# Perceiver cross-attention on eight cores: three heads' maxima beside the context's values, low parts by GpSimd, 14 quads per head

**Profile.** How to read it: one execution, slowest core, us unless ns; L and a number is a source line. 1 busy time by engine, 2 the same in 40 slices (tenths; PEclk the granted TensorE clock), 3 DMA queues, 4 the chain that set the end, 5 groups by cost and what they waited for, 6 DMA issues and landing times. The chain is left out here.

```text
span 1789.5 us, 23804 instructions; the slowest of 8 cores (1773.5 to 1789.5 us)
## 1 busy us (share of the span) xinstructions
PE 1692.3 (95%) x8947; PEld 985.3 (55%) x8947; DVE 1160.1 (65%) x1203; ACT 970.8 (54%) x1578; POOL 810.8 (45%) x361
## 2 busy tenths in 40 slices
PE   6999979999999999999999999999798997799999
PEld 5777757775333333333333333333586655588887
DVE  5865615444777777777777777774543785677776
ACT  3433323333676666666666666667432553267665
POOL 0100000002999999998999999997500111100000
PEclk9999989998999999999999999999899999799999
DMA  8799979657634554543545443340175423299995
GB/s 263 236 260 260 312 190 246 177 170 171 149 90 104 121 120 112 120 95 85 125 111 128 113 111 88 96 102 28 53 257 179 118 59 110 108 316 327 329 328 188
DMA packets 171383, 293.17 MB, mean 164 GB/s; under 512 B 14146, under 2 KB 92866, under 8 KB 157890
## 3 DMA queue, kind: packets, MB, share of 16 engines
q1 hardware_dynamic: 171268, 291.65, 57.5%
HBM read 230.44 MB, written 61.16 MB: 163 GB/s over the span
## 5 line engine op out<-in xcount | busy, mean ns | idle before, releaser
L752 DVE CUSTOM_DVE_ANT_0 ps<-ps,xa_bias 128x2048 f32<-128x2048 f32 x256 | 588.6, 2299 | 251.8 <-PE ps L567 251.7
L740 POOL TENSOR_TENSOR xa_sums<-xa_p,xa_sums 128x1024 f32<-128x1024 f32 x294 | 700.3, 2382 | 76.0 <-ACT xa_p L719 40.0
L719 ACT ACTIVATE xa_p<-ps 128x512 f32<-128x512 f32 x1024 | 543.7, 599 | 264.7 <-PE ps L612 261.9
L628 PE MATMUL ps<-xa_p,xa_v 128*32 128x512 f32 x2048 | 381.0, 618 | 0.0
L630 PE MATMUL ps<-xa_p,xa_ones 128*32 128x512 f32 x704 | 376.5, 617 | 0.0
L612 PE MATMUL ps<-xa_q,xa_k 98*128 98x512 f32 x1024 | 349.9, 441 | 1.0 <-ACT xa_q L688 0.7
L612 PEld LDWEIGHTS ps<-xa_q,xa_k 98*128 98x128 f32 x1024 | 169.7, 192 | 274.9 <-ACT xa_p L719 216.4
L740 POOL TENSOR_TENSOR xa_sums<-xa_p 128x1024 f32<-128x1024 f32 x16 | 38.1, 2382 | 368.5 <-ACT xa_p L719 368.5
L567 PE MATMUL ps<-xa_km,xa_qm 32*128 32x512 f32 x1024 | 130.6, 499 | 18.5 <-DVE xa_mx L752 18.5
L1643 DVE TENSOR_TENSOR ex_w_lo<-m_parts,ex_w_hi 128x2048 fp32r<-128x2048 f32 x62 | 141.5, 2282 | 0.0
L649 PE MATMUL ps<-w_hi,xa_k 128*128 128x512 f32 x480 | 123.3, 400 | 12.9 <-DVE xa_k L773 12.9
(11 more groups left out here) (234 smaller groups left out, 2171.6 us busy)
## 6 DMA issues: line engine op xcount, KB each, us to landing
m_parts<-in_w_gate_up SPq DMA_DIRECT2D x64, 1024.0 KB, 7.7
xa_k<-scr_k SPq DMA_DIRECT2D x192, 256.0 KB
c_raw<-in_ctx SPq DMA_DIRECT2D x31, 1024.0 KB, 12.6
xa_km<-scr_k SPq DMA_DIRECT2D x64, 256.0 KB, 5.5
xa_v<-scr_v SPq DMA_DIRECT2D x32, 512.0 KB, 7.8
scr_k<-proj_khi SPq DMA_DIRECT2D x15, 1024.0 KB, 13.7
scr_k<-proj_klo SPq DMA_DIRECT2D x15, 1024.0 KB, 17.3
scr_v<-xa_p SPq DMA_DIRECT2D x15, 1024.0 KB, 6.5
```

The costliest lines, as they stand in the source:

```text
L628: nc.tensor.matmul(g["ps"][j * XD:(j + 1) * XD, O, :], m["v"][:, n % 2, tile, :], weights(n, tile), start=(group == 0), stop=(tile + 3 >= ...
L719: nc.scalar.activation(m["p"][:, pair % RING, tile % 2 * BANK:(tile % 2 + 1) * BANK], g["ps"][:, SCORES + slot_of["score", n, tile] % SBAN ...
L740: nc.gpsimd.tensor_tensor(mine, m["p"][:, pair % RING, :], mine if i > 1 else m["p"][:, (n * PAIRS + on_pool[n][0]) % RING, :], ALU.add).t ...
L752: nc.vector.tensor_tensor_reduce(out=products, in0=products, in1=m["bias"][:, c].rearrange("p r x -> p (r x)"), scale=1.0, scalar=-3.0e38, ...
```

**Old kernel.**

| | before |
| --- | --- |
| median of 3 runs, us | 1788.02 (1784.63 to 2016.99) |
| profiled execution, us | 1791.3 |
| its span on the slowest core, us | 1789.5 |
| PE, DVE, ACT, POOL busy, share of span | 95%, 65%, 54%, 45% |
| values stage, about 235 to 425 us: matmuls of a quad | 80, in 19 quads with a look |
| heads stage, 470 to 1180 us of it: matmuls of a quad | 864 in 710 us, granted clock 0.99 |

**Task.**

```python
# x: (2, 512, 512); ctx_1024: (2, 8192, 512); 16 heads of 32
def _L0_xattn_ref(q, k, v, attention_mask, Wq, bq, Wk, bk, Wv, bv, Wo, bo):
    qm = _split_heads(q @ Wq.T + bq)
    km = _split_heads(k @ Wk.T + bk)
    vm = _split_heads(v @ Wv.T + bv)
    scores = jnp.einsum('bnlh,bnph->bnlp', qm, km) / np.sqrt(HEAD_DIM)
    scores = jnp.where(attention_mask[:, None, None, :], scores, MASK_FILL)
    attn = jax.nn.softmax(scores, axis=-1)          # over 8192 context rows
    out = jnp.einsum('bnlp,bnph->bnlh', attn, vm)
    return out.transpose(0, 2, 1, 3).reshape(B, L, D_MODEL) @ Wo.T + bo

x = x + _L0_xattn_ref(_layernorm(x), ctx_1024, ctx_1024, mask, ...)
x = x + _L0_attn_ref(_layernorm(x), ...)            # self-attention, 16 heads of 64
x = x + _L0_ffn_ref(_layernorm(x), ...)             # 8 experts, capacity 2
```

**Modification.** 48 quads (three heads) are spread over the slots of the values stage instead of 19, and the heads stage has 14 places per head instead of 16, at tiles 9g+2 (ahead of the group that is due) and 9g+5 (behind it). GpSimd forms the low parts of the raw tiles instead of VectorE. The row of maxima has three buffers, `turn` moves from tile 54 to 58, and the loads of the quads' operands are issued at other points: those of heads 2 and 3 in the values stage, the others between the quarters of the keys.

```diff
--- before.py
+++ after.py
@@ -394,10 +394,10 @@
     GROUPS = -(-TILES // 3)
     LAG = 3
     BEFORE, BEHIND = 0, 1
-    MAXIMA_AT = [(1, BEFORE), (5, BEFORE), (8, BEHIND), (11, BEFORE), (14, BEHIND), (20, BEFORE), (23, BEHIND), (29, BEFORE),
-                 (32, BEHIND), (38, BEFORE), (41, BEFORE), (44, BEHIND), (50, BEFORE), (54, BEFORE), (57, BEFORE), (62, BEFORE)]
-    TURN_AT, OUT_AT, LAST_AT = (54, BEHIND), (10, BEFORE), (50, BEFORE)
-    BEGUN = sum(at > LAST_AT for at in MAXIMA_AT)
+    MAXIMA_AT = [(9 * g + at, place) for g in range(7) for at, place in ((2, BEFORE), (5, BEHIND))]
+    TURN_AT, OUT_AT = (58, BEHIND), (10, BEFORE)
+    AHEAD = 3
+    LEADING_AT = {-(-(n - AHEAD - 1) * QUADS * QUARTERS // len(MAXIMA_AT)): n for n in range(AHEAD + 1, XH)}
     SPLIT_AT = [24, 30, 36, 42]
 
     def denominator_tile(group):
@@ -422,10 +422,10 @@
 
         if at not in MAXIMA_AT:
             return []
-        count = QUADS + n * QUADS + BEGUN + MAXIMA_AT.index(at)
+        count = AHEAD * QUADS + n * len(MAXIMA_AT) + MAXIMA_AT.index(at)
         return [divmod(count, QUADS)] if count < XH * QUADS else []
 
-    before = [divmod(i, QUADS) for i in range(QUADS + BEGUN)]
+    before = [divmod(i, QUADS) for i in range(AHEAD * QUADS)]
 
     def beside(j, t):
 
@@ -467,7 +467,7 @@
         m = buffers(nc, ctx, "xa", k=([P, KRING, QLEN], F32R), km=([P, 2, WIDE, BANK], F32R), bias=([P, WIDE, 4, BANK], BF16),
                     v=([P, 2, TILES, XD], F32), q=([P, 2, S], F32R), qm=([P, 2, S], F32R),
                     p=([P, RING, 2 * BANK], F32), sums=([P, 2, 2 * BANK], F32), ones=([P, XD], F32),
-                    mx=([P, 2, QB, WIDE], F32), row=([P, QB, P], F32R), unit=([P, P], F32R), o=([P, S], F32), den=([P, 2, QB], F32))
+                    mx=([P, 2, QB, WIDE], F32), row=([P, 3, QB, P], F32R), unit=([P, P], F32R), o=([P, S], F32), den=([P, 2, QB], F32))
 
 
         hi, lo = (m["k"][:, 1:KRING].rearrange("p s c -> p (s c)")[:, i * CTX // 2:(i + 1) * CTX // 2].rearrange("p (b k c) -> p b k c", b=2, k=KT)
@@ -523,6 +523,9 @@
                 sp.wait_ge(s["vout"], (j + 1) * NC4)
                 sp.dma_start(scr["v"][j].rearrange("h p c -> p h c"),
                              formed[:, j % 2].rearrange("p h c e -> p h (c e)")).then_inc(v_stored[j % 2], 16)
+                if j in (6, 10):
+                    sp.wait_ge(s["found"], QUADS if j == 6 else 2 * QUADS)
+                    load_leading(2 if j == 6 else 3)
                 if j == VF - 3:
                     for stored in v_stored:
                         sp.wait_ge(stored, 16 * VT // 4)
@@ -536,15 +539,16 @@
             load_k(3)
             load_k(4)
             for n in range(XH):
-                if n + 2 < XH:
-                    sp.wait_ge(s["found"], (n + 1) * QUADS)
-                    load_leading(n + 2)
                 if n + 1 < XH:
                     if n > 0:
                         sp.wait_ge(s["pv"], n * GROUPS)
                     for half in range(2):
                         load_v(n + 1, half)
                 for q in range(1, QUARTERS + 1):
+                    if n * QUARTERS + q - 1 in LEADING_AT:
+                        of = LEADING_AT[n * QUARTERS + q - 1]
+                        sp.wait_ge(s["found"], (of - 1) * QUADS)
+                        load_leading(of)
                     quarter = n * QUARTERS + q + QUARTERS
                     if quarter < XH * QUARTERS:
                         sp.wait_ge(s["scored"], (quarter - KRING + 1) * (TILES // QUARTERS))
@@ -580,7 +584,7 @@
                 pe.wait_ge(s["maxed"], n + 1)
                 out = slot_bank("turn", n)
                 for qb in range(QB):
-                    last = nc.tensor.matmul(out[:, qb * P:(qb + 1) * P], m["row"][:, qb, :], m["unit"][:], start=True, stop=True)
+                    last = nc.tensor.matmul(out[:, qb * P:(qb + 1) * P], m["row"][:, n % 3, qb, :], m["unit"][:], start=True, stop=True)
                 last.then_inc(s["turned"], 1)
 
             def outputs(n):
@@ -726,6 +730,10 @@
 
         @block.gpsimd
         def _(pool):
+            for j in range(VF):
+                pool.wait_ge(s["hi"], j + 1)
+                nc.gpsimd.tensor_tensor(lo[:, j % 2].rearrange("p k c -> p (k c)"), raw[:, j % 2].rearrange("p k c -> p (k c)"),
+                                        hi[:, j % 2].rearrange("p k c -> p (k c)").bitcast(F32), ALU.subtract).then_inc(s["lo"], 1)
             for n in range(XH):
                 mine = m["sums"][:, n % 2, :]
                 if n >= 2:
@@ -754,7 +762,7 @@
                                                accum_out=m["mx"][:, n % 2, qb, c:c + 1]).then_inc(s["looked"], 1)
                 if idx == QUADS - 1:
                     dve.wait_ge(s["looked"], (n + 1) * QUADS)
-                    nc.vector.tensor_reduce(m["row"][:, :, 3 * XD + 1], m["mx"][:, n % 2], AX_X, ALU.max).then_inc(s["maxed"], 1)
+                    nc.vector.tensor_reduce(m["row"][:, n % 3, :, 3 * XD + 1], m["mx"][:, n % 2], AX_X, ALU.max).then_inc(s["maxed"], 1)
 
             def give(n):
                 dve.wait_ge(s["folded"], n + 1)
@@ -768,11 +776,6 @@
                 dve.wait_ge(s["given"], n + 1)
                 nc.vector.tensor_tensor(g["o"][:, :, n], g["o"][:, :, n], bv[:, n * XD:(n + 1) * XD].unsqueeze(1).to_broadcast([P, QB, XD]), ALU.add)
 
-            def split_lo(j):
-                dve.wait_ge(s["hi"], j + 1)
-                nc.vector.tensor_tensor(lo[:, j % 2].rearrange("p k c -> p (k c)"), raw[:, j % 2].rearrange("p k c -> p (k c)"),
-                                        hi[:, j % 2].rearrange("p k c -> p (k c)").bitcast(F32), ALU.subtract).then_inc(s["lo"], 1)
-
             def split_outputs(k):
                 if k == 0:
                     dve.wait_ge(s["early"], 16 * len(early))
@@ -790,13 +793,10 @@
                                             late_sums if i > 1 else m["p"][:, ((XH - 1) * PAIRS + on_vector[0]) % RING, :], ALU.add
                                             ).then_inc(s["sum_dve"], 1)
 
-            split_lo(0)
             nc.vector.memset(words(m["row"][:]), 1.0)
             nc.vector.memset(words(m["q"][3 * XD:ROWS_K]), 1.0)
             nc.vector.memset(m["ones"][:], 1.0).then_inc(s["ones"], 1)
             for j in range(VF):
-                if j + 1 < VF:
-                    split_lo(j + 1)
                 for t in range(NC4):
                     for head, idx in beside(j, t):
                         if head == 0 and idx == 0:
```

**Predicted.** TensorE was taken to bound both stages, with GpSimd's floor just under it in the heads. The sum -36 + 20 + 2.5 + 1.5 = -12 us gave 1776 us, range 1762 to 1790.

**Effect.** New time over old: 1.0044, so close to no change.

After the change the kernel takes 1795.0 us (median of 6 runs) beside 1787.8 before; the ratio is 1.0044, 95% interval 1.0029 to 1.0059. It is 7 us slower, where 12 us less were forecast, and outside the range of 1762 to 1790 us.

A forecast was written before the change was run, and what follows sets the result against it.

The forecast's parts named there:

- The heads stage was to give 36 us: Heads stage: two fewer quads, less waiting for looks and fewer switches save TensorE 2.4 us per head over 15 heads.
- GpSimd's floor: Heads stage: GpSimd waits 2.5 us per head for exponentials, so needs about 50.1 us; gain may be clipped, hardly reversed.
- The strongest way to the other side: GpSimd's sums already limit heads: only 15 us gained there, 24 us more in values stage, 1797 us; no separate chance.
- TensorE's own saving: Heads stage: TensorE's period per head falls by 2.4 us, from 52.6 to 50.2 us, 36 us over 15 heads.
- the switches at three places inside a group of scores: Heads stage: three old quad places among a group's three scores cost an estimated 0.1 us each for the extra switch.
- The waits for the look were to go, 18 us: Heads stage: TensorE's 18.5 us idle at quads, waiting for the previous quad's look, goes; about 1.2 us per head.
- The values stage was to cost 20 us for quads: Values stage: 29 more quads at 0.68 us each add 20 us, with VectorE keeping up.
- plus 1.5 for loads: Values stage: two extra operand loads may delay raw tiles by 1 or 2 us, entered as 1.5.
- GpSimd's low parts were to cost 2.5 us at the start and be hidden after: Values stage: a low part takes GpSimd 4.8 us, hidden in a 13 us tile except the first, 2.5 us more.

**Why the prediction was wrong.**

**The main cause.** The change moved 29 quads out of a stage where another engine was about to take over as the limit. In the heads stage TensorE's own work fell, but GpSimd's chain of sums, 20 additions one behind the other at 2.51 us each and a fold of 1.28, needs about 51.6 us per head. The median head stopped there: 52.0 us from first score to first score before, 51.6 after (a sixteenth of the stage went from 52.2 to 51.4, as GpSimd has only half of the last head's sums). The matmuls of `outputs` began 2.4 us after the fold that they need before the change, and 0.10 us after it with the change. With GpSimd's additions cut from 1024 to 896 columns the heads stage of the changed kernel fell from 822.9 to 799.6 us and the kernel from 1795 us to 1769 and 1774 us in two runs; the same cut in the kernel before gave only 3.5 us there. Meanwhile the quads that moved were paid in full in the values stage, 19.1 us. So +19.1 in the values stage, -12.2 in the heads stage, +1.0 ahead and -0.9 behind make the 7 us.

**The heads stage was to give 36 us: wrong, 12.2.** This is the step that failed, and inside it the one on GpSimd's floor. The prediction named GpSimd as a bound and put it at 50.1 us per head, just under TensorE's new 50.2: it divided 40 us of waits for exponentials over the whole kernel by 16 heads. In the window from 460 to 1230 us (core 2) there were only 23.2 us of them; most of the rest is in the first head and in the last, where GpSimd has half the sums and 13.8 us of idle time, which says nothing about the others. 23.2 us over 14 heads are 1.7 us each, and from 52.7 us that leaves 51.0. Counting the sums themselves, 20 starts 2.51 us apart and the fold, gives 51.6 at once (they start as far apart before the change), and with it a gain of 1.0 us in a head of 52.6, 15 us in all, near the 12.2 measured. Slack has to be read from the stage in question, or better, the chain has to be added up with its gaps.

**The strongest way to the other side was the one that happened.** It said that GpSimd's sums are the heads' hidden limit, a head shrinks by 1 us (15 us in all), the values stage costs 24 us more and the time is 1797. A head shrank by 0.8 us (12.2 in all), the values stage and its start cost 20.1, and the time was 1795. The prediction had the mechanism and gave it too little weight; that 1797 came so close is in part luck, as both terms were some 3 us too large.

**TensorE's own saving was right.** With GpSimd's sums cut to 896 of 1024 columns in both kernels, so that GpSimd limits neither (it then waits 106 and 76 us for exponentials in the window of 770 us), the heads stage went from 831.6 to 799.6 us: 32 us, where 36 were forecast. A head without a half-clock stretch went from 52.0 to 49.8 us, 2.2 where 2.4 were forecast. Call one minus the granted clock, summed over the stage, the clock loss. Take TensorE's idle time (core 2, the same window) and the clock loss (mean of the cores) off each heads stage (mean of the cores), and what is left is roughly TensorE's work at full clock:

| heads stage, us | length | idle | clock loss | rest |
| --- | --- | --- | --- | --- |
| before | 835.1 | 17.1 | 16.5 | 801.5 |
| before, narrow sums | 831.6 | 16.2 | 13.9 | 801.5 |
| after | 822.9 | 10.1 | 25.6 | 787.2 |
| after, bias added in one operation from PSUM | 823.5 | 7.0 | 30.5 | 786.0 |
| after, two quads per head close behind another | 820.2 | 23.8 | 9.8 | 786.6 |
| after, narrow sums | 799.6 | 0.0 | 16.1 | 783.5 |
| after, narrow sums, the same two quads close | 809.0 | 16.7 | 5.8 | 786.5 |

The work fell by some 15 us (14 to 18): 29 quads at 0.43 us are 12.5. The remaining 2 to 5 us are of the size of the switches at three places inside a group of scores, which were put at 4.5; no run tells them apart. In the three kernels where GpSimd limits, idle time and clock loss move against each other from row to row while the length stays within 3.3 us: whatever TensorE is spared at one place it gives back at another.

**The waits for the look were to go, 18 us: they went, and brought little.** TensorE's two waits of 0.57 us per head, at quads three tiles behind another, are gone. Others came: VectorE's bias add, which took 0.29 us before, now runs into one of GpSimd's sums in 14 of 16 heads (median 2.36 us on core 2) and makes TensorE wait at the next quad, 8.0 us in six places. The Trainium skill, "SBUF — State Buffer", section "SBUF: two separate sides", says that GpSimd and a VectorE operation with two SBUF inputs share a pair of ports under an exclusive lock, held for the whole instruction. The trace agrees: in the head looked at, the add took 2.39 us and ended 0.15 us after GpSimd's sum, and the scaling ahead of it, which reads PSUM, stays at 0.29 us. But this is not the cause of the result: with the add replaced by an operation that reads PSUM those waits vanished and the time stayed, at a ratio to before of 1.0036.

**The clock was not in the sum.** On core 2 a stretch of 3.4 or 7 us at half clock followed the burst of 16 small matmuls of `outputs` in 7 heads before and in 11 after, mostly within 4 us. The clock loss grew from 16.5 to 25.6 us. It does not explain the result beside GpSimd: with two waits per head put back it is 9.8 us and the heads stage takes 820.2 us against 822.9, and with GpSimd relieved, where TensorE sets the pace, a head with a half-clock stretch took 51.3 us beside 49.8 without. Both are under GpSimd's 51.6, so by these figures one such stretch in a head costs the changed kernel nothing; two of 7 us on core 2 lie in heads of 54.6 and 53.3 us. Why fewer waits go with more time at half clock these runs do not settle.

**The values stage was to cost 20 us for quads, plus 1.5 for loads: the quads right, 19.1; of the loads nothing is seen.** That is 29 quads at 0.66 us, and in the trace after a slot with a quad has a median of 3.38 us, one without 2.72. A quad costs more there than its 0.43 us in the heads. TensorE waited for nothing new: in the 205 us window it was idle only 14.9 us, in two waits for low parts, 14.1 of it at the first tile. With its start 1.0 us later the whole side came to 20.1 us, where 24 were forecast.

**GpSimd's low parts were to cost 2.5 us at the start and be hidden after: right.** From the end of the first cast to the first matmul it took 4.64 us, before the change 2.38, 2.3 more. (That the stage started only 1.0 us later is chance: the cast itself ended 1.3 us sooner, mean of the cores.) A low part took 4.59 us where 4.8 were estimated. The Trainium skill, "GPSIMD Engine Reference", section "Elementwise — side-by-side cycle accounting", has 4497 ns against VectorE's 2293 for an addition of 2048 columns; the trace agrees, 4.59 and 2.29 us. Behind the first tile TensorE waited only 0.8 us for a low part in the whole stage. That GpSimd was the better place was not foreseen: with the low parts back on VectorE, beside its 48 looks, the values stage took 208.5 instead of 198.1 us.

**What to carry to other kernels.**

When an engine is spared work in a stage, first add up the next engine's chain for one period of that stage, gaps included, and stop counting the gain there; a mean of waits over the whole kernel hides how little slack is left. Moving work out of a stage pays only down to that floor, and is paid in full where the work lands if that engine has no slack there. A wait that shows in the trace of an engine with slack is no promise: here one edit took 8 us of TensorE's waits for the look away, another added 15, and neither moved the time.

**What the hardware showed that was not expected.**

- A VectorE addition of 128 x 128 elements took 0.29 us or 2.36 us (median) by whether GpSimd was in a sum; the product ahead of it, with one operand in PSUM, took 0.29 us either way.
- Putting back 16.7 us of waits, with GpSimd relieved, lengthened the heads stage by only 9.4 us, as the clock loss fell from 16.1 to 5.8 us. On core 2 one head then had a half-clock stretch behind `outputs`, five before.
- GpSimd's chained sums leave a gap of 0.13 us each: over 20 sums 2.6 us of a 51.6 us head.
